# The token of each expert slot: by 64 indirect scatters into DRAM and five loads back, or by one-hot matmuls

## The chip, the core and the metric

One NeuronCore of a Trainium2 chip runs the whole kernel. The metric is the device time of one execution in microseconds (us), the median of several runs.

## What is computed

8 x 1024 tokens of width 512 go through a token-shift mixture of experts with hash routing, and the result is added to the input. Cut to what matters (B=8, T=1024, D=512, F=1024, E=16, N=8192, C=N/E=512):

```python
xprev = jnp.concatenate([shift_state[:, None, :], x[:, :-1]], axis=1)
xk = x + (xprev - x) * time_maa_k
xr = x + (xprev - x) * time_maa_r
e_idx = token_ids.reshape(N) * 5099 % E
pos = (rank of the token among those of its expert, in token order)
slot = jnp.where(pos < C, e_idx * C + pos, E * C)      # E*C: dropped
buf = jnp.zeros((E * C + 1, D)).at[slot].set(xk.reshape(N, D))
expert_in = buf[:E * C].reshape(E, C, D)
h = jnp.square(jax.nn.relu(jnp.einsum('ecd,edf->ecf', expert_in, w_key)))
expert_out = jnp.einsum('ecf,efd->ecd', h, w_value)
y = concatenate([expert_out, 0])[slot]                 # dropped tokens: 0
r = jax.nn.sigmoid(jnp.einsum('btd,ed->bte', xr, w_recept))
return x + r * y
```

## The kernel before, in words

**Numbers.** Every fp32 matrix product is made of three fp32r products: high part by high part, high by low, low by high. ScalarE casts to the high part (`xr_hi`, `xk_hi`, `wk_hi`, `wv_hi`, `h_hi`), and VectorE subtracts it from the value to get the low part (`xr_lo` and so on).

**Phase 1, receptance.** G=16 groups of 512 tokens, each in KD=4 slices of 128 of the contraction, give 64 chunks; chunk n = 4g+k is `receptance(g, k)` (line 865), 12 matmuls of 128x128 by 512 into four PSUM banks; the first three are `first_receptance` (line 845). For chunk n, ScalarE makes `mix` (`base_xr`, line 433), VectorE adds the shifted part (`mix_xr`, line 687), ScalarE casts `xr_hi` (`split_xr`, line 445), VectorE makes `xr_lo` (`split_xr`, line 693), and TensorE waits for `s_rlo`. `mix` has five slots; `base_xr(n)` waits for the low part of chunk n-5. At the end of a group ScalarE makes the four `sigmoids(g)` (line 452), which SyncE stores into `gates` in DRAM. From group 3 on they stand in ScalarE's order behind its work of chunk 4g+3, so what follows them there waits until TensorE has finished chunk 4g+3. VectorE's loop (line 768) counts with r; iteration r mixes up to chunk r+5 and splits chunk n=r+4.

**Routing.** In the iterations of VectorE that `DVE_ROUTE` lists (line 82), `next(route)` runs the next piece of the generator `routing` (line 563): one-hot of the experts, running counts by a scan, off them the slot of each token; dropped tokens get the empty slots left over. TensorE adds counts over partitions in `count` (after chunk `PE_COUNT`=12) and `count_drops` (after chunk 22). Each piece that needs them waits on `s_count`. At the end each token has a slot number `slot_i` = 128 a + b. The inverse, which token a slot holds, is made by TensorE: VectorE makes one-hots of b (`oh_b`, four pieces), of a (`oh_a`), and of a times a code of the token (`oh_aw`); `invert` (line 894, after chunk 41) adds 64 products of 128x128 by 64 into `inv_ps`, the bits of which are the tokens; `spread` (line 903, after chunk 44) copies them with four matmuls to four quarters of partitions. VectorE makes of it `row_tok` (the token of each slot) and, in iteration 45, `row_pair` (line 678), the row numbers for the gathers of x and its shifted neighbour.

**Gathers.** GpSimd waits for `s_rows` (set by `row_pair`), then issues in this order: `gather_pairs(0)` (16 indirect gathers of 128 rows of 1 KB into `pair_even`), four `gather_cur(0, t)` (rows of x for the residual), waits for the last mix of phase 1, `gather_pairs(1)` into `pair_odd`, waits for all stores of the gates, `gather_gate(0, t)`, and then for each expert e `gather_pairs(e+2)`, its four result scatters into `out` and the next expert's gathers.

**Phase 2, experts.** For each expert VectorE transposes and mixes four slices `mix_xk(e, c)` (lines 711 to 716: two transposes, a difference, a multiply-add), ScalarE casts `xk_hi` (line 469), VectorE makes `xk_lo` (line 721). For expert 0 this is done in iterations r = 60 to 63 (`FIRST_XK`), and the first key weights are split in iterations 46, 49, 52, 55 (`FIRST_KEY`, line 698); for later experts it is done beside the expert ahead. `mix_xk(0, 0)` waits for all 16 gathers of `pair_even`. `up(e, m)` (line 912, m = 0 to 7) is 12 matmuls; `up(e, 0)` waits before each slice k for `wk_lo` and `xk_lo` of that slice. `down(e, t)` (line 930) is 24 matmuls. Then `result` (lines 739, 742) and the scatter (line 389).

The order of each engine is written out by hand; there is no scheduler. The memory of the routing tensors is used again by `wk_hi` and what follows it, so ScalarE's first split of a key weight (`split_weight(0)`, iteration 46) waits for `s_rows`.

Of the kernel before, what the change touches and what calls it, by code (L numbers as in the profile page):

```python
# [15 lines left out]
P = 128  # L16
# [8 lines left out]
JB = 2  # L25


def moe_token_shift(nc, x, pairs, xs_t, ids, maa_k, maa_r, w_recept_t, w_key, w_value, out, gates):
# [34 lines left out]
    JG = J // JB  # L63
# [9 lines left out]
    N_CONST = 7  # L73

    CODE_SHIFT = 23 - (J.bit_length() - 1)
    CODE_BASE = (127 - P // 2 + 6) * J
    assert J == 64
# [3 lines left out]
    PE_COUNT, PE_DROP, PE_INVERT, PE_SPREAD = 12, 22, 41, 44  # L81
    DVE_ROUTE = (6, 8, 14, 16, 18, 19, 24, 25, 26, 28, 29, 30, 32, 33, 34, 36, 37, 42, 45)
# [4 lines left out]
    with ExitStack() as ctx:  # L87
# [10 lines left out]
        ident = sb("ident", [P, P], F32)  # L98
# [4 lines left out]
        sigmoid_table = sb("sigmoid_table", [P, 1], F32)  # L103
        mask = sb("mask", [P, A], F32)
# [31 lines left out]
        with ExitStack() as routing:  # L136
# [67 lines left out]
        inv_ps = rt_bank[:, P:P + A]  # L204
        tok_ps = rt_bank[:, 2 * P:2 * P + Q * A]
# [21 lines left out]
        s_ident = sem("s_ident")  # L227
        s_table = sem("s_table")
        s_const = sem("s_const")
        s_index = sem("s_index")  # L230
# [4 lines left out]
        s_oh = sem("s_oh")  # L235
        s_inv = sem("s_inv")
        s_tok = sem("s_tok")
        s_spread = sem("s_spread")
# [6 lines left out]
        s_rlo = sem("s_rlo")  # L245
        s_R = sem("s_R")
# [16 lines left out]
        s_res = sem("s_res")  # L263

# [3 lines left out]
        def _(sp):  # L268
# [63 lines left out]
        def _(pool):  # L332
# [11 lines left out]
            pool.wait_ge(s_zero, 2)  # L344
# [3 lines left out]
            pool.wait_ge(s_zero, 3)  # L348
# [42 lines left out]

            pool.wait_ge(s_rows, 1)
# [31 lines left out]
        def _(act):  # L424
            def base_xr(n):
# [5 lines left out]
                if n >= MIX_SLOTS:  # L431
                    act.wait_ge(s_rlo, n - MIX_SLOTS + 1)
# [104 lines left out]
        def _(dve):  # L537
# [230 lines left out]
            for r in range(1 - KD, G * KD):  # L768
# [10 lines left out]
                if n < G * KD:  # L779
                    split_xr(n)  # L780
# [222 lines left out]
```

## Time and profile before

| | |
|---|---|
| median of 3 runs | 887.35 us (887.12 to 887.51) |
| profiled execution, its own time | 887.15 us |
| its span | 885.4 us |
| granted TensorE clock, mean | 0.999 |
| busy: TensorE, VectorE, GpSimd, ScalarE | 878.9, 732.4, 518.6, 418.1 us |
| DMA | 186.41 MB, mean 211 GB/s |

The profile shows one execution. The span is the time from the first to the last instruction in the trace; the device time is 1.75 us longer. "Busy" is the time in which at least one instruction of the engine runs. Times in rows are us from the span's start unless ns is said. PE is TensorE, PEld its weight loads, DVE VectorE, ACT ScalarE, POOL GpSimd, SP SyncE; a q behind the name is the engine's queue of instructions. GpSimd's DMAs have their descriptors made by the engine itself, so each takes time of it.

### The profile page before, as it was taken

Reading aid. Unit: us, or ns where it says so; the run is one execution under the profiler, and the core shown is the slowest. Engines: PE = TensorE matmul, PEld = TensorE weight load, DVE = VectorE, ACT = ScalarE, POOL = GpSimd, SP = SyncE. Lnnn points to the kernel's source line nnn. Section 1 sums busy time; section 2 is a strip of 40 time slices with the busy share of each in tenths; the row PEclk is TensorE's granted clock in tenths of the full one; section 3 lists DMA queues with packets and bytes.
Section 4 is the critical chain, followed back from the end, with each engine's and each line's share of the span. In section 5 each row is a group of like instructions: output and inputs, shape, how many; then the busy total and the mean of one; then the engine's idle time right before and its main releaser. Section 6 shows DMA issues by size and latency. Waiting matters only on the chain.

```text
span 885.4 us, 10907 instructions
## 1 busy us (share of the span) xinstructions
PE 878.9 (99%) x3920; PEld 723.9 (82%) x3920; DVE 732.4 (83%) x1019; ACT 418.1 (47%) x647; POOL 518.6 (59%) x468
## 2 busy tenths in 40 slices
PE   9999999999999999999999999999999999999997
PEld 6888888888888888888888888888888888888886
DVE  6786856879898989898989898989898988889862
ACT  7675667554444444444343434353535353535350
POOL 2000007677767677767676777677767776772411
PEclk9999999999999999999999999999999999999999
DMA  8765558775848484848484858575757575765521
GB/s 279 272 226 188 181 189 298 242 237 168 277 157 280 147 289 140 296 135 294 142 290 148 282 161 272 166 263 172 261 176 252 185 249 195 233 198 171 172 91 47
DMA packets 74054, 186.41 MB, mean 211 GB/s; under 512 B 11792, under 2 KB 12304, under 8 KB 74000
## 3 DMA queue, kind: packets, MB, share of 16 engines
q1 hardware_dynamic: 46064, 101.67, 35.7%
q0 software_dynamic: 27648, 83.91, 27.5%
q8 instruction: 31, 0.51, 0.3%
q14 instruction: 23, 0.19, 0.1%
q10 hardware_dynamic: 288, 0.13, 0.1%
HBM read 152.11 MB, written 33.55 MB: 210 GB/s over the span
## 4 chain that ended last, share of the span: by engine, by line
PE 99%; issue 1%; POOL 0%; DVE 0%; POOLq 0%
PE acc L835 32%; PE acc L837 32%; PE acc L836 32%; PE acc L843 0%; PE acc L853 0%; PE acc L857 0%; PE acc L861 0%; PE rt_bank L899 0%; POOLq L87 0%; POOL out L389 0%; DVE gate L739 0%; DVE xrow L742 0%; POOL warm L335 0%; PE rt_bank L907 0%; PE rt_bank L886 0%
## 5 line engine op out<-in xcount | busy, mean ns | idle before, releaser
L382 POOL DMA_INDIRECT pair_even<-pairs,row_pair x128 | 140.0, 1094 | 165.3 <-DVE row_pair L678 126.6
L475 ACT ACTIVATE hid<-acc 128x512 f32<-128x512 f32 x128 | 76.8, 600 | 266.0 <-PE acc L837 266.0
L835 PE MATMUL acc<-xk_hi,wk_hi 128*128 128x512 f32 x512 | 199.5, 390 | 0.0
L837 PE MATMUL acc<-xk_hi,wk_lo 128*128 128x512 f32 x512 | 199.4, 389 | 0.0
L836 PE MATMUL acc<-wv_lo,h_hi 128*128 128x512 f32 x512 | 199.3, 389 | 0.0
L837 PE MATMUL acc<-wv_hi,h_lo 128*128 128x512 f32 x512 | 199.2, 389 | 0.0
L835 PE MATMUL acc<-wv_hi,h_hi 128*128 128x512 f32 x512 | 199.2, 389 | 0.0
L836 PE MATMUL acc<-xk_lo,wk_hi 128*128 128x512 f32 x512 | 199.2, 389 | 0.0
L382 POOL DMA_INDIRECT pair_odd<-pairs,row_pair x128 | 139.4, 1089 | 43.4 <-issue 38.7
L389 POOL DMA_INDIRECT out<-xrow,row_tok x64 | 85.8, 1340 | 113.2 <-DVE xrow L742 103.7
L727 DVE TENSOR_TENSOR hid<-hid 128x512 f32<-128x512 f32 x128 | 88.4, 691 | 51.6 <-ACT hid L475 49.8
L837 PEld LDWEIGHTS acc<-xk_hi,wk_lo 128*128 128x128 f32 x512 | 96.1, 188 | 20.3
L836 PEld LDWEIGHTS acc<-xk_lo,wk_hi 128*128 128x128 f32 x512 | 96.1, 188 | 20.2
L835 PEld LDWEIGHTS acc<-wv_hi,h_hi 128*128 128x128 f32 x512 | 96.1, 188 | 20.1
L835 PEld LDWEIGHTS acc<-xk_hi,wk_hi 128*128 128x128 f32 x512 | 96.1, 188 | 20.0
L837 PEld LDWEIGHTS acc<-wv_hi,h_lo 128*128 128x128 f32 x512 | 96.1, 188 | 20.0
L836 PEld LDWEIGHTS acc<-wv_lo,h_hi 128*128 128x128 f32 x512 | 96.1, 188 | 20.0
L835 PE MATMUL acc<-wr_hi,xr_hi 128*128 128x512 f32 x244 | 95.4, 391 | 0.0
L837 PE MATMUL acc<-wr_hi,xr_lo 128*128 128x512 f32 x244 | 95.0, 389 | 0.0
L836 PE MATMUL acc<-wr_lo,xr_hi 128*128 128x512 f32 x244 | 94.9, 389 | 0.0
L364 POOL DMA_INDIRECT xrow<-x,row_tok x64 | 79.7, 1246 | 20.6 <-issue 18.6
L731 DVE TENSOR_TENSOR h_lo<-hid,h_hi 128x512 fp32r<-128x512 f32 x128 | 88.1, 688 | 1.4
(122 smaller groups left out, 1217.6 us busy)
## 6 DMA issues: line engine op xcount, KB each, us to landing
raw<-w_key SPq DMA_DIRECT2D x64, 512.0 KB, 4.3
raw<-w_value SPq DMA_DIRECT2D x64, 512.0 KB, 4.0
gates<-gate SPq DMA_DIRECT2D x64, 256.0 KB, 2.6
xT<-xs_t SPq DMA_DIRECT2D x63, 256.5 KB, 4.2
pair_even<-pairs,row_pair POOLq DMA_INDIRECT x128, 3.2
pair_odd<-pairs,row_pair POOLq DMA_INDIRECT x128, 3.1
xrow<-x,row_tok POOLq DMA_INDIRECT x64, 5.0
gate<-gates,row_tok POOLq DMA_INDIRECT x64, 4.4
```

The source lines that it names most:

```text
L364: pool.indirect_dma_start(dst, None, table, bass.IndirectOffsetOnAxis(rows[:, a:a + 1], 0)).then_inc(s, 16)
L382: pool.indirect_dma_start(pair[e % 2][:, i, :], None, pairs, bass.IndirectOffsetOnAxis(row_pair[:, a:a + 1], 0)).then_inc(s_pair[e % 2], 16)
L389: pool.indirect_dma_start(out, bass.IndirectOffsetOnAxis(row_tok[:, a:a + 1], 0), xrow[:, t, :], None).then_inc(s_scat[t], 16)
L475: act.activation(hid[:, n % H_SLOTS, :], acc[n % 4][:, :], ACT.Relu).then_inc(s_relu, 1)
L727: dve.tensor_tensor(h, h, h, ALU.mult).then_inc(s_sq, 1)
L731: dve.tensor_tensor(h_lo[:, n % KF, :], hid[:, n % H_SLOTS, :], h_hi[:, n % KF, :].bitcast(F32), ALU.subtract).then_inc(s_hlo, 1)
L835: pe.matmul(bank[:, :], hi, m_hi, start=first, stop=False)
L836: pe.matmul(bank[:, :], hi, m_lo, start=False, stop=False)
L837: return pe.matmul(bank[:, :], lo, m_hi, start=False, stop=last)
```

## The change

The inversion and the spread on TensorE go, with the one-hots. Each token's slot is turned into a place b*64 + a in a DRAM tensor of 8192 words. GpSimd scatters the token numbers there with 64 indirect DMAs of 128 words each, waits until all have landed, and issues four loads (`tok_q`, one for each quarter of the partitions) and one (`row_tok`) back. VectorE makes `row_pair` from `tok_q` in its iteration 52; the other ten pieces of the routing run in iterations 0, 1, 4 to 7 and 9 to 12, and TensorE's counts come after chunks 6 and 10. In chunks 4 to 16 GpSimd makes `xr_lo` in place of VectorE. The ids are loaded earlier, the identity is gone, `split_weight(0)` waits for `place`, and three routing operations have their memory laid out the other way round.

```diff
-    PE_COUNT, PE_DROP, PE_INVERT, PE_SPREAD = 12, 22, 41, 44
-    DVE_ROUTE = (6, 8, 14, 16, 18, 19, 24, 25, 26, 28, 29, 30, 32, 33, 34, 36, 37, 42, 45)
+    PE_COUNT, PE_DROP = 6, 10
+    DVE_ROUTE = (0, 1, 4, 5, 6, 7, 9, 10, 11, 12, 52)
+    POOL_LOW = range(4, 17)
...
+        slot_tok = nc.dram_tensor("slot_tok", (N, 1), I32, kind="Internal").ap()
...
+        def await_low(eng, n):
+            if n in POOL_LOW:
+                eng.wait_ge(s_rlo_pool, n - POOL_LOW.start + 1)
+            else:
+                eng.wait_ge(s_rlo, n + 1 - sum(i < n for i in POOL_LOW))
...
@@ sync
                 sp.dma_start(wr_raw[:, k, :], w_recept_t[k * P:(k + 1) * P, :]).then_inc(s_wrec[k], 16)
+                if k == 1:
+                    sp.dma_start(id_i, ids.rearrange("b (q j) -> (b q) j", j=J)).then_inc(s_ids, 16)
...
-            sp.dma_start(id_i, ids.rearrange("b (q j) -> (b q) j", j=J)).then_inc(s_ids, 16)
@@ gpsimd
-            pool.memset(ident[:, :], 0.0).then_inc(s_zero, 1)
-            pool.wait_ge(s_zero, 1)
-            pool.affine_select(out=ident[:, :], in_=ident[:, :], compare_op=ALU.not_equal, fill=1.0,
-                               base=0, pattern=[[-1, P]], channel_multiplier=1).then_inc(s_ident, 1)
...
-            pool.iota(code_i[:, :], [[1, J]], base=CODE_BASE, channel_multiplier=J).then_inc(s_const, 1)
-            pool.iota(index_b[:, :, :], [[1, P], [0, JB]], base=0, channel_multiplier=0,
-                      **small_ints).then_inc(s_index, 1)
+            pool.iota(tok_id[:, :], [[1, J]], base=0, channel_multiplier=J).then_inc(s_zero, 1)
...
+            for n in POOL_LOW:
+                g, k = divmod(n, KD)
+                pool.wait_ge(s_rhi, n + 2)
+                pool.tensor_tensor(xr_lo[:, g % 2, k, :], mix[:, n % MIX_SLOTS, :],
+                                   xr_hi[:, g % 2, k, :].bitcast(F32),
+                                   ALU.subtract).then_inc(s_rlo_pool, 1)
+            pool.wait_ge(s_zero, 3)
+            pool.wait_ge(s_place, 1)
+            for j in range(J):
+                pool.indirect_dma_start(slot_tok, bass.IndirectOffsetOnAxis(place[:, j:j + 1], 0),
+                                        tok_id[:, j:j + 1], None).then_inc(s_put[j % 4], 16)
+            for i in range(4):
+                pool.wait_ge(s_put[i], 16 * J // 4)
+            for q in range(Q):
+                lanes = slice(q * BLOCK, (q + 1) * BLOCK)
+                pool.dma_start(tok_q[lanes, :].rearrange("r (b a) -> r b a", b=Q),
+                               slot_tok.rearrange("(b r a) o -> r b (a o)", b=Q, r=BLOCK)).then_inc(s_tok, 16)
+            pool.dma_start(row_tok[:, :], slot_tok.rearrange("(p a) o -> p (a o)", p=P)).then_inc(s_tok, 16)
             pool.wait_ge(s_rows, 1)
             gather_pairs(0)
@@ scalar
                 if n >= MIX_SLOTS:
-                    act.wait_ge(s_rlo, n - MIX_SLOTS + 1)
+                    await_low(act, n - MIX_SLOTS)
...
                 if n == 0:
-                    act.wait_ge(s_rows, 1)
+                    act.wait_ge(s_place, 1)
...
-            act.wait_ge(s_ident, 1)
-            act.activation(sigmoid_table[:, :], ident[:, 0:1], ACT.Sigmoid)
+            act.wait_ge(s_warm, 1)
+            act.activation(sigmoid_table[:, :], warm[:, 0:1], ACT.Sigmoid)
@@ vector, routing
-                step(dve.tensor_tensor(prod[:, :, :], over(v["drop_rank"], E), over_j(empty_excl),
-                                       ALU.is_ge))
+                step(dve.tensor_tensor(prod_je, v["drop_rank"].unsqueeze(2).to_broadcast([P, J, E]),
+                                       over(empty_excl[:, :], J), ALU.is_ge))
...
-                step(dve.tensor_copy(a_b[:, :], v["a_i"]), False)
-                step(dve.tensor_copy(b_b[:, :], v["b_i"]))
-                yield
-                dve.wait_ge(s_index, 1)
-                for q in range(4):
...
-                    step(dve.tensor_tensor(oh_b[:, gs, :, :], by_group(b_b[:, js], P),
-                                           each_group(index_b[:, :, :], JG // 4), ALU.is_equal), q == 3)
-                    yield
...
-                dve.wait_ge(s_inv, 1)
...
+                dve.scalar_tensor_tensor(place[:, :], v["b_i"], A, v["a_i"], ALU.mult,
+                                         ALU.add).then_inc(s_place, 1)
                 step(dve.tensor_scalar(quarter_i[:, :], lane_i[:, :], BLOCK.bit_length() - 1, None,
                                        ALU.logical_shift_right))
...
+                step(dve.tensor_copy(quarter[:, :], quarter_i[:, :]))
+                yield
-                dve.wait_ge(s_spread, 1)
...
+                dve.wait_ge(s_tok, 16 * (Q + 1))
                 dve.tensor_scalar(row_pair[:, :].rearrange("p (a b) -> p b a", b=Q),
-                                  pair_bits[:, :].rearrange("p (b a) -> p b a", b=Q), float(Q),
+                                  tok_q[:, :].rearrange("p (b a) -> p b a", b=Q), float(Q),
                                   quarter[:, 0:1], ALU.mult, ALU.add).then_inc(s_rows, 1)
...
-                if n < G * KD:
+                if n < G * KD and n not in POOL_LOW:
                     split_xr(n)
@@ tensor
-                pe.wait_ge(s_rlo, k + 1)
+                await_low(pe, k)
...
-                pe.wait_ge(s_rlo, g * KD + k + 1)
+                await_low(pe, g * KD + k)
...
-            def invert():
-                pe.wait_ge(s_oh, 1)
...
-            def spread():
-                pe.wait_ge(s_tok, 1)
...
-                    for part, at in ((count, PE_COUNT), (count_drops, PE_DROP),
-                                     (invert, PE_INVERT), (spread, PE_SPREAD)):
+                    for part, at in ((count, PE_COUNT), (count_drops, PE_DROP)):
```

## Rows read from the trace of the kernel before

**Rows 1.** The page, part 1: busy us, share of the span, instructions.

```profile
PE 878.9 (99%) x3920; PEld 723.9 (82%) x3920; DVE 732.4 (83%) x1019; ACT 418.1 (47%) x647; POOL 518.6 (59%) x468
```

**Rows 2.** The waits, TensorE only: us in total, times, longest us.

```profile
PE acc L843 <- POOL warm L335: 1.4, 1, 1.4
```

**Rows 3.** The timeline, TensorE: start us, us, engine, line, operation [idle before].

```profile
120.73 0.39 PE L837 MATMUL acc<-wr_hi,xr_lo 128*128 128x512 f32 x1
120.96 2.11 PE L899 MATMUL rt_bank<-oh_aw,oh_b 128*128 128x64 bf16 x64
...
123.22 0.39 PE L836 MATMUL acc<-wr_lo,xr_hi 128*128 128x512 f32 x1
...
131.20 0.29 PE L907 MATMUL rt_bank<-slot_code,select 128*128 128x64 bf16 x4
```

**Rows 4.** The timeline at chunk 5 and at VectorE's iteration 12.

```profile
18.31 0.61 ACT L445 CAST xr_hi<-mix 128x512 fp32r<-128x512 f32 x1
...
19.12 0.68 DVE L693 TENSOR_TENSOR xr_lo<-mix,xr_hi 128x512 fp32r<-128x512 f32 x1
...
19.85 0.19 PEld L835 LDWEIGHTS acc<-wr_hi,xr_hi 128*128 128x128 f32 x1 [0.39 <-DVE xr_lo L693]
...
44.46 0.68 DVE L693 TENSOR_TENSOR xr_lo<-mix,xr_hi 128x512 fp32r<-128x512 f32 x1
```

**Rows 5.** The timeline in the first 7 us, GpSimd's set-up and a VectorE operation.

```profile
1.72 0.29 POOL L338 TENSOR_SCALAR_AFFINE_SELECT ident<-ident 128x128 f32<-128x128 f32 x1 [0.24 <-POOL ident L336]
...
4.46 0.91 DVE L755 SCALAR_TENSOR_TENSOR mix<-mix,maar,xT 128x256 f32<-128x256 f32 x2
...
4.80 0.29 POOL L350 TENSOR_SCALAR_AFFINE_SELECT tri<-tri 128x128 bf16<-128x128 bf16 x1
...
5.56 1.53 POOL L359 IOTA index_b<- 128x256 bf16 x1
```

**Rows 6.** Groups by line, 0 to 230 us: busy us, mean ns | idle before.

```profile
L639 DVE TENSOR_TENSOR oh_b<-b_b,index_b 128x2048 bf16<-128x2048 bf16 x4 | 4.9, 1218 | 0.0
...
L579 DVE TENSOR_TENSOR_SCAN cum<-segment,onehot 128x1024 f32<-128x1024 bf16 x1 | 2.3, 2286 | 0.0
```

**Rows 7.** GpSimd's DMAs: groups of 133 to 156 us and whole span, then the timeline.

```profile
L382 POOL DMA_INDIRECT pair_even<-pairs,row_pair x16 | 17.2, 1074 | 131.1 <-DVE row_pair L678 126.6 <-issue 4.6
...
L389 POOL DMA_INDIRECT out<-xrow,row_tok x64 | 85.8, 1340 | 113.2 <-DVE xrow L742 103.7 <-issue 9.4
...
133.66 1.33 POOL L382 DMA_INDIRECT pair_even<-pairs,row_pair  x1 [126.57 <-DVE row_pair L678]
...
153.78 1.63 POOL L382 DMA_INDIRECT pair_even<-pairs,row_pair  x1 [0.30 <-issue]
```

**Rows 8.** Tile row_pair, 100 to 232 us: ns min/median/max, first and last start.

```profile
L382 POOL DMA_INDIRECT pair_even<-pairs,row_pair x32: 945/958/1907, 133.7 to 215.5; - x32
...
DMA to landing us min/median/max: 2.7/3.8/6.1
```

**Rows 9.** The timeline at VectorE's iteration 52 and from there to expert 0.

```profile
153.36 1.23 DVE L698 TENSOR_TENSOR wk_lo<-raw,wk_hi 128x1024 fp32r<-128x1024 f32 x1
...
167.36 0.70 DVE L711 STREAM_TRANSPOSE prev_t<-pair_even 128x512 f32<-128x512 f32 x1
...
173.56 0.69 DVE L721 TENSOR_TENSOR xk_lo<-prev_t,xk_hi 128x512 fp32r<-128x512 f32 x1 [0.65 <-ACT xk_hi L469]
...
180.48 1.46 DVE L721 TENSOR_TENSOR xk_lo<-prev_t,xk_hi 128x512 fp32r<-128x512 f32 x2
...
183.10 0.39 PE L835 MATMUL acc<-xk_hi,wk_hi 128*128 128x512 f32 x1
```

**Rows 10.** The timeline's warm-up; then windows of 1 us: busy, PEclk, DMA.

```profile
1.39 4.02 PE L843 MATMUL acc<-warm 128*128 128x512 bf16 x9 [1.39 <-POOL warm L335]
...
880.00:881.00 1.00, 0.39 (x2) 0.00 (x0) 0.57 (x1) 0.00 (x0) 0.00 (x0) 1.00 0.00 0
...
884.00:885.00 1.00, 0.00 (x0) 0.00 (x0) 0.00 (x0) 0.00 (x0) 0.00 (x0) 0.50 0.38 148
```

More of the change, by code:

```diff
@@ L103, in moe_token_shift @@
         sigmoid_table = sb("sigmoid_table", [P, 1], F32)
+        tok_id = sb("tok_id", [P, J], I32)
+        place = sb("place", [P, J], I32)
+        tok_q = sb("tok_q", [P, Q * A], I32)
+        lane_i = sb("lane_i", [P, 1], I32)
+        quarter_i = sb("quarter_i", [P, 1], I32)
+        quarter = sb("quarter", [P, 1], F32)
         mask = sb("mask", [P, A], F32)
@@ L234, in moe_token_shift @@
         s_count = sem("s_count")
-        s_oh = sem("s_oh")
-        s_inv = sem("s_inv")
+        s_place = sem("s_place")
+        s_put = [sem(f"s_put{i}") for i in range(4)]
         s_tok = sem("s_tok")
-        s_spread = sem("s_spread")
         s_rows = sem("s_rows")
@@ L245, in moe_token_shift @@
         s_rlo = sem("s_rlo")
+        s_rlo_pool = sem("s_rlo_pool")
         s_R = sem("s_R")
@@ L616, in routing @@
                                        ALU.add, ALU.add))
-                step(dve.tensor_tensor(prod[:, :, :], over(v["drop_rank"], E), over_j(empty_excl),
-                                       ALU.is_ge))
+                step(dve.tensor_tensor(prod_je, v["drop_rank"].unsqueeze(2).to_broadcast([P, J, E]),
+                                       over(empty_excl[:, :], J), ALU.is_ge))
                 yield
-                step(dve.tensor_tensor(prod[:, :, :], prod[:, :, :], over_j(filled), ALU.mult))
+                step(dve.tensor_tensor(prod_je, prod_je, over(filled[:, :], J), ALU.mult))
                 yield
-                step(dve.tensor_reduce(v["slot_drop"], by_slots(prod), AX_X, ALU.add))
+                step(dve.tensor_reduce(v["slot_drop"], prod_je, AX_X, ALU.add))
                 yield
@@ L652, in routing @@
                 step(dve.tensor_tensor(mask[:, :].rearrange("p (e t) -> p e t", t=ST),
                                        slot_pos[:, :].unsqueeze(1).to_broadcast([P, E, ST]),
-                                       filled[:, :].unsqueeze(2).to_broadcast([P, E, ST]), ALU.is_lt),
-                     False)
-                yield
-                dve.wait_ge(s_ident, 1)
-                step(dve.tensor_copy(select[:, :, :, :],
-                                     ident[:, :].rearrange("p (b r) -> p b r", b=Q).unsqueeze(2)
-                                     .to_broadcast([P, Q, Q, BLOCK])), False)
@@ L662, in routing @@
-                dve.wait_ge(s_inv, 1)
-                step(dve.tensor_scalar(slot_bits[:, :], inv_ps[:, :].bitcast(I32), CODE_SHIFT, None,
-                                       ALU.logical_shift_right), False)
-                dve.tensor_copy(slot_code[:, :], inv_ps[:, :]).then_inc(s_tok, 1)
-                dve.wait_ge(s_tok, 1)
-                step(dve.tensor_scalar(row_tok[:, :], slot_bits[:, :], CODE_BASE, None, ALU.subtract))
+                                       filled[:, :].unsqueeze(2).to_broadcast([P, E, ST]), ALU.is_lt))
@@ L669, in routing @@
+                dve.scalar_tensor_tensor(place[:, :], v["b_i"], A, v["a_i"], ALU.mult,
+                                         ALU.add).then_inc(s_place, 1)
                 step(dve.tensor_scalar(quarter_i[:, :], lane_i[:, :], BLOCK.bit_length() - 1, None,
                                        ALU.logical_shift_right))
-                step(dve.tensor_scalar(quarter[:, :], quarter_i[:, :], float(-CODE_BASE * Q), None,
-                                       ALU.add))
+                step(dve.tensor_copy(quarter[:, :], quarter_i[:, :]))
@@ L673, in routing @@
                 yield
-                dve.wait_ge(s_spread, 1)
-                step(dve.tensor_scalar(pair_bits[:, :], tok_ps[:, :].bitcast(I32), CODE_SHIFT, None,
-                                       ALU.logical_shift_right))
+                dve.wait_ge(s_tok, 16 * (Q + 1))
                 dve.tensor_scalar(row_pair[:, :].rearrange("p (a b) -> p b a", b=Q),
-                                  pair_bits[:, :].rearrange("p (b a) -> p b a", b=Q), float(Q),
+                                  tok_q[:, :].rearrange("p (b a) -> p b a", b=Q), float(Q),
@@ L892, in count_drops @@
                           stop=True).then_inc(s_count, 1)
-            def invert():
-                pe.wait_ge(s_oh, 1)
-                for j in range(J):
-                    jg, i = divmod(j, JB)
-                    mm = pe.matmul(inv_ps[:, :], oh_b[:, jg, :, i], oh_aw[:, jg, :, i],
-                                   start=(j == 0), stop=(j == J - 1))
-                mm.then_inc(s_inv, 1)
-            def spread():
-                pe.wait_ge(s_tok, 1)
-                for b in range(Q):
-                    mm = pe.matmul(tok_ps[:, b * A:(b + 1) * A],
-                                   select[:, b, :, :].rearrange("p q r -> p (q r)"), slot_code[:, :],
-                                   start=True, stop=True)
-                mm.then_inc(s_spread, 1)
             def up(e, m):
```

48 lines of the change are left out of this document (4 added, 44 removed).

## The prediction

> **What bounds the kernel now.** I read the page's busy shares first: TensorE is busy 878.9 of 885.4 us and the next engine, VectorE, 732.4 [rows 1]. Then the list of waits for TensorE alone: it waits once in the whole execution, 1.4 us before its warm-up [rows 2]; its weight loads, which the list counts apart, waited 0.39 us more in front of chunk 5 [rows 4]. So two things only can move the time: matmuls that go, and new waits of TensorE, which nothing gives back later, since no gap is left behind them. The timeline comes next, in the four places that the change touches: the inversion and the spread on TensorE [rows 3], chunks 4 to 6 [rows 4], GpSimd's queue [rows 7, 8], and the hand-over from receptance to experts [rows 9]. "Chunk c" is the c-th twelve-matmul step of receptance; from chunk 5 at 19.85 to the first expert's first matmul at 183.10 there are 59 of them in 163.3 us [rows 4, 9], 2.73 us each once the removed matmuls are taken out.
>
> **Removed from TensorE.** The 64 inversion matmuls stand between 120.73 and 123.22. Of those 2.49 us the two matmul steps of 2.73/12 = 0.227 us that remain take 0.45, so 2.04 us go. The four spread matmuls are 0.29 us at most, partly overlapped; I take 0.22 [rows 3]. Sum: **-2.26 us**. The two counts stay and only change places.
>
> **Removed from VectorE, nothing gained.** One-hots (4.9 us for the first of three kinds), casts and the two waits inside receptance [rows 6]: TensorE never waited for them, so they are worth 0. For the same reason the inner order of the second reduction is worth 0.
>
> **Routing in chunks 4 to 16.** VectorE's first ten routing steps move from its iterations 6 to 36 to iterations 0 to 12 (iteration r prepares chunk r+4). The longest single piece is the scan, 2.29 us [rows 6]. In iteration 4 it now waits for the counts, which TensorE makes only after chunk 6, at about 25.9 (20.35 + 2 x 2.73); behind that wait stand the mixes for chunks 10 and later, which TensorE wants from 34 on: covered. Iteration 12's split ran at 44.46 before [rows 4]; eight small operations of about 0.2 us follow it, so `place` is ready at about 46. In its favour VectorE drops 13 splits of 0.68 us. If that cover went, each us of lateness would be a us of TensorE. The earlier load of the ids costs SyncE one issue of 0.43 us while it waits for a weight anyway: 0.
>
> **Low parts on GpSimd.** It did no operation with two inputs before. Bounds from its rows: a one-input select of 128 columns takes 286 ns, of which some 130 is fixed, hence 0.75 us for 512 columns; the dearest per column is the iota of 256 in 1.53 us, hence 3.05 for 512 [rows 5]. I take twice the select's slope, 0.13 + 2 x 0.62 = 1.37 us, as it is an ordinary stream like the select with a second input, and the iota has a pattern of its own. One place is exposed: `xr_hi` of chunk 5 is ready at 18.92, VectorE's low part came at 19.80 and TensorE went on at 19.85 [rows 4]. GpSimd would be done at 20.35: **+0.5 us**. At 0.75 us it would gain up to 0.15; at 3.05, above 2.73 a chunk, the 13 chunks would end about 5 us late. Does VectorE hold GpSimd up? A select took 286 ns with VectorE idle and 294 ns inside a two-input VectorE operation [rows 5]: no. The Trainium skill, GPSIMD Engine Reference (Key points), states contention of GpSimd with VectorE instructions that have two SBUF inputs. Were it a full lock-out, the low part of chunk 5 would wait for the scan and cost some 2.5 us in place of 0.5; that is a rival below.
>
> **Scatters and loads.** 64 scatters of 128 words, GpSimd's queue, from 46. A scatter of this size is not in the trace. An indirect gather cost 1074 ns + 0.30 of issue between 133 and 156, beside the same receptance work; the least is 0.95 + 0.30 = 1.25; the output's scatters of 2 KB rows, mean 1340, make 1.64 [rows 7, 8]. All have 128 rows, so I take the gather's 1.37 beside the same work. The last one starts at 46 + 63 x 1.37 = 132.3, lands 5 us later (I take it between the median and the longest landing of gathers, as it writes to DRAM) [rows 8], then five loads of about 1.4 us on the same queue and a landing of 3.8: `s_tok` complete near 147 (139 at 1.25, 165 at 1.64). VectorE asks for it in iteration 52, whose key split ended at 154.6 [rows 9], now 1.8 earlier: 152.8. So the wait itself costs 0, with 6 us of room; the pace at which it begins to cost is 1.46 us a scatter. The 8192 word writes meet the loads of x, which are issued groups ahead: 0.
>
> **The step that is moved past its cover.** `row_pair` leaves VectorE in iteration 52 instead of 45, at 153.3 instead of 133.4. Behind it, in GpSimd's order, are the 16 pair gathers of expert 0. Before, they started at 133.66 and 153.78 [rows 7] and VectorE took them up at 167.36 [rows 9]: some 10 us of slack hid them. Now the first starts at 153.6, the last 20.1 us later at 173.7, and it lands after 3.8 us (2.7 to 6.1) [rows 8]: 177.5. VectorE then needs its whole chain of four transposed and mixed slices and their low parts: 167.36 to 181.94 less 0.65 of idle, 13.9 us [rows 9], so the last low part stands at 191.4. TensorE would want it, 2.04 us into the first expert group, at 183.10 - 1.8 + 2.04 = 183.35. **+8.05 us**, in several gaps (1.3 us or so, 2.7, 2.8, then 0.1), since the slices come one by one. At the fastest pace (15 x 1.25, landing 2.7) it is 5.6; with a landing of 6.1, 10.4. ScalarE has its xk casts before the last sigmoids and follows within 0.7. Later gathers are late too, expert 1's pairs by about as much as TensorE itself is by then, and the low parts made of them belong to the next expert, some 20 us on: 0.
>
> **Clock.** TensorE's granted clock was 1.00 when it stopped at 880.39, and 0.50 (1.2 instead of 2.4 GHz) in 884 to 885, about 3.5 us later [rows 10]. The gaps above are shorter than that and broken by matmuls, so I take 0; a fall would cost about 2.5 us (a matmul of 0.23 then takes 0.45, as the warm-up's nine in 4.02 us did, for some 5 us) [rows 10].
>
> **Sum** against the profiled execution's 887.15 us (its span 885.4 plus 1.75; 0.2 below the median of 887.35): 887.15 - 2.26 + 0.5 + 8.05 = **893.4 us**. A measurement here can tell about 0.2%, 1.8 us, from no change.
>
> **The rivals.**
> (a) *The gathers are in time*, and only the matmuls count: 887.15 - 2.26 + 0.5 = 885.4, faster. It decides at pairs landed by 183.35 - 13.9 = 169.4, 8 us sooner than worked out. For it speaks only that VectorE might reach iteration 52 sooner; against it, that this iteration follows ScalarE's sigmoids of chunk 51, and no gather took less than 0.945 us and 0.30 of issue [rows 7, 8]. 5%; a half-way case that ends within 0.2%, 3%.
> (b) *Scatters too slow*, `s_tok` comes after 152.8: at 1.64 us each it comes at 165, 12 us late, and all of it adds to the gathers' lateness: 905.4. For it: word writes are far from any row. 11%. The Trainium skill, DMA: Bandwidth & Descriptors (Specifications), says that writes under 512 B become read-modify-write. In this kernel that would slow the landings, which have the 6 us of room, rather than the issues; no run here has shown it.
> (c) *The clock falls* in the gaps: 895.9. 10%.
> (d) *GpSimd locked out by VectorE* in chunks 4 to 16: 2.0 more, 895.4; decided by whether low parts of 1.4 us stretch past 2.7. 4%.
>
> **How the numbers follow.** The forecast has 67%, and by its own bounds (stall of 5.6 to 10.4, low part between gain and 1 us more) lies between 890.1 and 896.3. With (c) and (d) inside, and a mild form of (b) up to a lateness of 4 us, 890.0 to 899.5 holds 8 in 10. Faster 5%, same 3%, slower 92%.
>
> **What would show it.** Right: in the changed profile the chain of waits names VectorE's `xk_lo` before the first expert group, 6 to 9 us in sum between 181 and 192; no 64-matmul group; scatters at 1.25 to 1.45 us; `row_pair` near 153; VectorE idle from about 165 until the pairs land; from 192 on the same matmul pace as before. Wrong: TensorE with no wait there (then (a)), a wait of VectorE for the loads of `tok_q` (b), granted clock of 0.5 near 185 to 195 (c), waits in front of chunks 5 to 16 of more than 1 us (d).

## The result and the profile after

The changed kernel takes **898.63 us** (median of 6 runs, 898.30 to 899.46) against 887.43 before in the same comparison (6 runs, 887.12 to 888.18): 1.0126 times the time before, 95% interval 1.0113 to 1.0139. The forecast was 893.4, in a range of 890.0 to 899.5. The profiled execution of the changed kernel took 897.89 us, its span 896.1; that of before 887.15 and 885.4. So 10.7 us have to be found in the trace.

The page of the changed kernel, busy time of the engines [rows 1] and the granted clock in 40 slices:

```profile
PE 880.7 (98%) x3852; PEld 723.1 (81%) x3852; DVE 723.6 (81%) x992; ACT 417.0 (47%) x647; POOL 602.0 (67%) x547
...
PEclk9999999979999999999999999999999999999999
```

TensorE has 68 matmuls fewer (64 inversion, 4 spread) and is busy *longer*, and one slice shows a clock of 0.7. The waits, TensorE only (us in total, times, longest us), where before there was the warm-up's alone [rows 2]; a sixth, of 0.2, lies in the start:

```profile
PE acc L799 <- DVE xk_lo L685: 5.9, 3, 2.1
PE acc L807 <- POOL warm L324: 1.4, 1, 1.4
PE acc L799 <- ACT gate L456: 1.3, 1, 1.3
PE acc L799 <- POOL xr_lo L378: 1.0, 3, 0.6
PE rt_bank L855 <- DVE drop_total L609: 0.4, 1, 0.4
```

Two places, then: the first expert, and the early chunks. A matmul still runs while the next weight load waits, so the early losses are read better on the weight loads (the timeline, TensorE's weight loads, of the stretch 14 to 60 us; before, it held one wait for data, of 0.39 us [rows 4]):

```profile
20.09 0.19 PEld L799 LDWEIGHTS acc<-wr_hi,xr_hi 128*128 128x128 f32 x1 [1.00 <-POOL xr_lo L378]
...
23.31 0.19 PEld L799 LDWEIGHTS acc<-wr_hi,xr_hi 128*128 128x128 f32 x1 [0.62 <-POOL xr_lo L378]
...
26.59 0.19 PEld L799 LDWEIGHTS acc<-wr_hi,xr_hi 128*128 128x128 f32 x1 [0.31 <-POOL xr_lo L378]
...
38.20 0.10 PEld L855 LDWEIGHTS rt_bank<-drop_total,tri 128*128 128x128 bf16 x1 [0.85 <-DVE drop_total L609]
...
55.49 0.19 PEld L799 LDWEIGHTS acc<-wr_hi,xr_hi 128*128 128x128 f32 x1 [1.76 <-ACT gate L456]
```

The next two fences are the timelines of VectorE and of GpSimd in the same stretch:

```profile
15.08 1.28 DVE L569 CAST residue_b<-residue 128x16 bf16<-128x16 int32 x1
...
18.82 3.37 DVE L579 TENSOR_TENSOR_SCAN cum<-segment,onehot 128x1024 f32<-128x1024 bf16 x1
22.22 1.08 DVE L583 CAST totals<-cum 128x16 bf16<-128x16 f32 x1
...
34.33 2.01 DVE L600 TENSOR_REDUCE slot_keep<-prod 128x64 f32<-128x1024 f32 x1
```

```profile
15.04 1.29 POOL L378 TENSOR_TENSOR xr_lo<-mix,xr_hi 128x512 fp32r<-128x512 f32 x1 [9.35 <-ACT xr_hi L449]
18.63 4.63 POOL L378 TENSOR_TENSOR xr_lo<-mix,xr_hi 128x512 fp32r<-128x512 f32 x2 [2.30 <-ACT xr_hi L449]
...
35.15 1.30 POOL L378 TENSOR_TENSOR xr_lo<-mix,xr_hi 128x512 fp32r<-128x512 f32 x1 [1.57 <-ACT xr_hi L449]
```

They are read together. The cast of 16 columns ends at 16.36, when GpSimd's subtraction ends (16.33). The scan took 2.29 before [rows 6] and takes 3.37 now: it starts 0.19 into GpSimd's first subtraction and is longer by about what was left of that. GpSimd's second subtraction, that of chunk 6, starts at about 20.0 inside the scan and ends at 23.26, about 1.1 after the scan's end at 22.19, and the cast at 22.22 ends with it, at 23.30. Each engine's instruction stands still until the one that the other had begun is over. The reduction at 34.33 has one input and holds nobody up: the subtraction beside it takes its 1.30, and the reduction itself 2.01, where it takes 1.99 with no subtraction beside it (run e3 below).

Now the new route of the tokens. The tile `slot_tok` (the first two lines of its view: duration in ns min/median/max, first and last start), and in the last line its landings:

```profile
L387 POOL DMA_INDIRECT slot_tok<-tok_id,place x64: 963/967/1357, 52.9 to 134.4; - x64
L393 POOL DMA_DIRECT2D tok_q<-slot_tok x4: 548/568/637, 138.5 to 140.3; - x4
...
DMA to landing us min/median/max: 2.1/3.1/5.3
```

`place` was ready at 52.0, the 64 scatters ran at 81.5 / 63 = 1.29 us each, and the loads were issued by 141.4, 14 us ahead of `row_pair`. That step and what follows, in the timelines of VectorE and GpSimd, beside [rows 7, 8, 9]:

```profile
152.95 0.75 DVE L651 SCALAR_TENSOR_TENSOR mix<-xT,maar,mix 128x512 f32<-128x512 f32 x1 [4.53 <-ACT mix L437]
...
155.55 0.46 DVE L642 TENSOR_SCALAR row_pair<-tok_q,quarter 128x256 int32<-128x256 int32 x1
```

```profile
156.29 1.19 POOL L365 DMA_INDIRECT pair_even<-pairs,row_pair  x1 [14.91 <-DVE row_pair L642]
...
177.17 0.96 POOL L365 DMA_INDIRECT pair_even<-pairs,row_pair  x1 [0.30 <-issue]
```

```profile
180.06 0.71 DVE L675 STREAM_TRANSPOSE prev_t<-pair_even 128x512 f32<-128x512 f32 x1 [11.55 <-DMA pair_even<-pairs,row_pair]
...
185.57 0.68 DVE L685 TENSOR_TENSOR xk_lo<-prev_t,xk_hi 128x512 fp32r<-128x512 f32 x1
...
189.03 0.68 DVE L685 TENSOR_TENSOR xk_lo<-prev_t,xk_hi 128x512 fp32r<-128x512 f32 x1
...
192.49 1.46 DVE L685 TENSOR_TENSOR xk_lo<-prev_t,xk_hi 128x512 fp32r<-128x512 f32 x2
```

VectorE sat idle 11.55 us until the pairs had landed. GpSimd had been idle 14.91 us with the loads long issued: nothing in the new route of the tokens was late, only the iteration in which `row_pair` stands. TensorE at the same place, timeline and windows of the clock:

```profile
183.92 0.39 PE L801 MATMUL acc<-wr_hi,xr_lo 128*128 128x512 f32 x1
186.41 0.59 PE L799 MATMUL acc<-xk_hi,wk_hi 128*128 128x512 f32 x1 [2.10 <-DVE xk_lo L685]
...
189.86 0.77 PE L799 MATMUL acc<-xk_hi,wk_hi 128*128 128x512 f32 x1 [2.01 <-DVE xk_lo L685]
...
193.32 0.76 PE L799 MATMUL acc<-xk_hi,wk_hi 128*128 128x512 f32 x1 [1.84 <-DVE xk_lo L685]
```

```profile
185.00:186.00 1.00, 0.00 (x0) 0.00 (x0) 1.00 (x2) 0.31 (x1) 0.70 (x1) 1.00 0.53 168
186.00:187.00 1.00, 0.59 (x2) 0.52 (x3) 0.96 (x3) 0.31 (x1) 1.00 (x1) 0.80 0.43 135
187.00:196.00 9.00, 5.15 (x11) 3.11 (x11) 6.69 (x11) 3.19 (x6) 6.87 (x8) 0.50 0.39 114
196.00:197.00 1.00, 1.00 (x4) 0.79 (x3) 0.11 (x1) 0.75 (x2) 0.70 (x2) 0.58 1.15 410
```

Three gaps, one per slice, and after the first the granted clock (in a window's row the third number from the end) is 0.50 (1.2 GHz) for nine microseconds. The matmul after the last wait, the seventh of the expert, would have started at 183.92 + 7 x 0.227 = 185.51 and started at 193.32: 7.8 us late. From there to the 21st expert matmul at 198.26 are 14 steps in 4.94 us instead of 3.18: 1.8 us for the clock. The account of the two profiled executions:

| | us | forecast |
|---|---|---|
| start, up to chunk 3 | -0.4 | 0 |
| inversion and spread | -2.26 | -2.26 |
| early waits (chunks 3 to 63: 168.60 became 170.01, plus the 2.26) | +3.67 | +0.5 |
| late gathers, at full clock | +7.8 | +8.05 |
| clock | +1.8 | 0 |
| from the 21st expert matmul to the last (692.37 and 692.39) | 0.0 | 0 |
| sum | +10.6 | +6.3 |

### The profile page after: what moved, and what is told of

Same layout as the page of the kernel before. It is cut to its first block, busy times and chain, and to the rows that moved or that the text cites. A ratio compares the mean times of both kernels' runs of the same rounds, so it can differ in the third digit from the quotient of the medians.

```text
span 896.1 us, 10821 instructions
## 1 busy us (share of the span) xinstructions
PE 880.7 (98%) x3852; PEld 723.1 (81%) x3852; DVE 723.6 (81%) x992; ACT 417.0 (47%) x647; POOL 602.0 (67%) x547
## 4 chain that ended last, share of the span: by engine, by line
PE 89%; DVE 5%; issue 2%; POOL 2%; ACT 1%; DMA 1%; POOLq 0%; ACTq 0%; DVEq 0%
PE acc L799 29%; PE acc L801 29%; PE acc L800 29%; POOL pair_even L365 2%; DVE mix L651 1%; DVE cum L579 0%; DMA wr_raw<-w_recept_t 0%; DVE prev_t L680 0%; PE acc L817 0%; ACT mix L437 0%; DVE prev_t L678 0%; DMA pair_even<-pairs,row_pair 0%; DVE prev_t L675 0%; PE acc L821 0%; PE acc L825 0%
## 5 line engine op out<-in xcount | busy, mean ns | idle before, releaser
L372 POOL DMA_INDIRECT out<-xrow,row_tok x64 | 83.8, 1310 | 103.6 <-DVE xrow L706 92.6
L347 POOL DMA_INDIRECT xrow<-x,row_tok x64 | 76.3, 1193 | 25.8 <-issue 17.7
L651 DVE SCALAR_TENSOR_TENSOR mix<-xT,maar,mix 128x512 f32<-128x512 f32 x63 | 49.8, 794 | 52.8 <-ACT mix L437 52.6
```

The lines of the kernel that those rows point to most:

```text
L347: pool.indirect_dma_start(dst, None, table, bass.IndirectOffsetOnAxis(rows[:, a:a + 1], 0)).then_inc(s, 16)
L372: pool.indirect_dma_start(out, bass.IndirectOffsetOnAxis(row_tok[:, a:a + 1], 0), xrow[:, t, :], None).then_inc(s_scat[t], 16)
L651: dve.scalar_tensor_tensor(slot, xT[:, g % X_SLOTS, k, 0:C], maar[:, k:k + 1], slot, ALU.mult, ALU.add).then_inc(s_mix, 1)
```

## The experiments

The claims to test were: (1) the position of `row_pair` alone makes the late gathers, not the scatters; (2) GpSimd and VectorE hold each other up, with no shared data needed; (3) the early order of the routing costs something on its own; (4) the clock is a cost of its own. Rivals: a general slowing by 64 more DMAs, lateness that the new route of the tokens brings, and an early loss made by GpSimd's slower subtraction alone. "Phases" below are read off TensorE's timeline: the first from the start of chunk 3 to the start of the last matmul of chunk 63, the second from there to the 21st expert matmul. In profiled executions they were 168.60 and 4.76 us before, 170.01 and 14.34 after. The start ahead of chunk 3 differs between executions (chunk 3 at 13.91 in the changed kernel, 16.06 in e1, 16.42 in e2), so times in two runs are compared from a point of TensorE's own. Beside e1 to e4 the kernel before took 887.54 us, beside e5 to e8 886.97, beside e9 to e11 887.29.

**e1: `row_pair` two iterations earlier.**

```diff
-    DVE_ROUTE = (0, 1, 4, 5, 6, 7, 9, 10, 11, 12, 52)
+    DVE_ROUTE = (0, 1, 4, 5, 6, 7, 9, 10, 11, 12, 50)
```

> The changed kernel with its last routing step in VectorE's iteration 50 instead of 52, nothing else. Late-gather theory: row_pair comes at about 147.6 instead of 155.6, the last pair gather starts 8 us earlier (near 169) and lands near 172, the four xk slices are ready at 186, when TensorE wants the last. The three waits of TensorE before expert 0 (7.8 us with full clock) and the fall of the clock behind them (1.8 us) go: 889.0 us, 9.6 less than 898.6, with granted clock of 0.999. Rival (the time was lost to the 8192 word writes or to the DMA queues, and the waits only move): 895 us or more.

889.70 us (9 runs, 889.06 to 891.24), 1.0025 of before [1.0015, 1.0034]. 8.9 us are back by one number, where 9.6 were expected. `row_pair` ran at 149.19, the transposes at 174.51, TensorE has no wait for `xk_lo`, and the clock is 0.999. The phases: 169.98 (as after) and 5.07. All 64 scatters are still there, so their cost is none that can be seen.

**e2: low parts of chunks 4 to 16 back on VectorE**, and **e3: both edits.**

```diff
-    POOL_LOW = range(4, 17)
+    POOL_LOW = range(0)
```

> The changed kernel with all low parts made by VectorE (POOL_LOW empty), row_pair still in iteration 52. Contention theory: of the 3.7 us that TensorE loses in chunks 5 to 16 most comes from GpSimd and VectorE holding each other up while GpSimd subtracts (scan 3.37 instead of 2.29 us, a cast 1.28 instead of 0.18, GpSimd's subtractions up to 3.26 us instead of 1.28); without them VectorE's operations are back at their times of before and TensorE loses 0.4 to 1.5 us: 895.5 to 897 us. Rival (the routing is too dense for VectorE in any case, and the 13 subtractions of 0.69 us come on top): TensorE loses as much or more, 898.5 to 901 us.

> Both edits together: row_pair in iteration 50 and all low parts on VectorE. If the two costs are separate, the gains add: 886.0 to 887.5 us by the contention theory (about the kernel before, 887.4, or a little under it), 889 to 891 if VectorE is too full without GpSimd's help.

e2: 897.58 (4 runs, 897.18 to 898.77), 1.0109 [1.0095, 1.0124], just above what was expected. e3: 887.77 (11 runs, 887.02 to 890.01), 1.0003 [0.9994, 1.0012], also just above. The early phase is 167.91 in e3 against 169.98 in e1: with GpSimd making the low parts, 2.1 us more are lost in the profiled executions, 1.9 in the medians. In e2 taking them back brought 1.05 only; 0.5 us of what TensorE gained early it lost again in the gathers (14.88 us for the second phase against 14.34). With GpSimd out of it the scan takes 2.28 and the cast of 16 columns 0.17. What is left of the early loss, 167.91 - (168.60 - 2.26) = 1.6 us, is one wait that the forecast had not seen (e2, TensorE's weight loads, then VectorE):

```profile
26.30 0.19 PEld L799 LDWEIGHTS acc<-wr_hi,xr_hi 128*128 128x128 f32 x1 [1.65 <-DVE xr_lo L657]
```

```profile
21.93 2.28 DVE L579 TENSOR_TENSOR_SCAN cum<-segment,onehot 128x1024 f32<-128x1024 bf16 x1
...
24.90 0.74 DVE L651 SCALAR_TENSOR_TENSOR mix<-xT,maar,mix 128x512 f32<-128x512 f32 x1
25.56 0.69 DVE L657 TENSOR_TENSOR xr_lo<-mix,xr_hi 128x512 fp32r<-128x512 f32 x1
```

The weight load is that of chunk 6. Its cast was ready at 22.2 (21.59 + 0.61), but in VectorE's queue the scan, at the end of iteration 1, and the mix of chunk 7 stand ahead of its low part, which runs at 25.56. In the changed kernel GpSimd makes that low part, and the same scan reaches it through the hold: TensorE waits 0.62 us at 23.31. Its largest early wait, 1.76 at 55.49, is gone in e2 and e3, and the one at 38.20 falls from 0.85 to 0.26. So 2.1 and 1.6 split the loss between kernels; they are not two stretches of the changed kernel's trace. How much of the 2.1 is the hold and how much only GpSimd's slower subtraction (1.28 us for 0.69), no run separates; e8 shows that the hold alone can cost TensorE time.

**e4: the changed kernel, TensorE kept busy in the gaps** with products of zeros into a bank that nobody reads.

```diff
+                    if e == 0 and m == 0 and k < 3:
+                        for i in range((9, 11, 11)[k]):
+                            pe.matmul(rt_bank[:, :], warm[:, 0:P], warm[:, :], start=True, stop=True)
```

> The changed kernel with 9, 11 and 11 matmuls of a zero tile (bf16, 512 columns, into a bank nobody reads) ahead of TensorE's waits for the first three xk slices of expert 0. Clock theory: the granted clock stays at 1.00 from 184 to 197 and the 1.8 us of slow matmuls go: 896.8 us. The waits for VectorE themselves stay. Rival (the clock fall is paid inside the waits and costs nothing by itself): 898.6 us as before, or up to 1 us more where the fillers run past the slices.

897.20 (4 runs, 896.28 to 897.46), 1.0103 [1.0088, 1.0118]: 1.4 below the changed kernel, where 1.8 was expected. The clock stays at 1.00 throughout (184 to 198), and the second phase is 12.79 instead of 14.34, that is 1.55 us of the clock. Part of it goes again behind that phase, in a new wait (waits, TensorE):

```profile
PE acc L799 <- DVE h_lo L695: 0.9, 1, 0.9
```

From the 21st expert matmul to the last it is 693.55 instead of 692.39, so the two profiled executions differ by 0.4 us only (897.46 and 897.89). The clock is a cost of its own in the second phase, of about the size worked out; of the whole time, between 0.4 us (profiled executions) and 1.4 (medians) hangs on it.

**e5: low parts on VectorE, routing spread wider, `row_pair` in 49.**

```diff
-    PE_COUNT, PE_DROP = 6, 10
-    DVE_ROUTE = (0, 1, 4, 5, 6, 7, 9, 10, 11, 12, 52)
+    PE_COUNT, PE_DROP = 8, 12
+    DVE_ROUTE = (0, 5, 7, 8, 9, 10, 12, 13, 14, 15, 49)
-    POOL_LOW = range(4, 17)
+    POOL_LOW = range(0)
```

> A version meant to beat both: the changed kernel with all low parts on VectorE, the routing steps put into iterations where VectorE stood idle before (0, 5, 7 to 10, 12 to 15), the counts after chunks 8 and 12, and row_pair in iteration 49. If the early loss is only a matter of where VectorE has slack, TensorE's wait of 1.65 us before chunk 7 and the 0.6 us before expert 0 go, place comes at about 52, the 64 scatters end near 134 and the loads are there before iteration 49 (near 143): 885.0 to 885.6 us, which is the kernel before less its 2.26 us of inversion and spread. Rival (the tables only shift, and the scatters then come too late): 886.5 to 889 us, with a wait of VectorE for the loads.

889.86 (5 runs, 889.46 to 892.36), 1.0045 [1.0031, 1.0059]: the rival had the cause, and the time lies 0.9 above its range too. `place` came at 54.4, and now the scatters are the limit (VectorE's timeline):

```profile
146.22 0.47 DVE L642 TENSOR_SCALAR row_pair<-tok_q,quarter 128x256 int32<-128x256 int32 x1 [3.15 <-DMA row_tok<-slot_tok]
```

So the new route needs some 92 us from `place` to the loads' landing; that is what bounds how early `row_pair` can stand. The early phase is down to 167.14, but the second is 9.15: one gap of 2.43 us before the expert's seventh matmul, at 185.31, and behind it the clock falls here too (0.50 from 187 to 189).

**e6: the kernel before, `row_pair` alone late.** The tensors that it needs get memory of their own, and ScalarE's `split_weight(0)` waits for the spread, so that nothing else moves.

```diff
-    DVE_ROUTE = (6, 8, 14, 16, 18, 19, 24, 25, 26, 28, 29, 30, 32, 33, 34, 36, 37, 42, 45)
+    DVE_ROUTE = (6, 8, 14, 16, 18, 19, 24, 25, 26, 28, 29, 30, 32, 33, 34, 36, 37, 42, 52)
...
-                    act.wait_ge(s_rows, 1)
+                    act.wait_ge(s_spread, 1)
```

> The kernel before, inversion on TensorE and all, with row_pair alone moved from iteration 45 to 52 (its inputs kept in memory of their own, and the first key split waits for the spread instead of row_pair). Late-gather theory: three waits before expert 0, 7.5 to 8 us in sum at full clock, and 1.8 us of slow matmuls behind them: 897 us (896 to 898). Rival (the word writes, or the loads back, had a part in the late gathers): 890 to 894 us.

897.54 (4 runs, 897.05 to 898.08), 1.0119 [1.0103, 1.0134]: +10.6 us without a single scatter, and the clock falls here too (0.993). Its waits, TensorE:

```profile
PE acc L835 <- DVE xk_lo L721: 6.8, 3, 2.5
```

**e7: the kernel before, with the early routing and GpSimd's low parts, the rest left alone.**

```diff
-    PE_COUNT, PE_DROP, PE_INVERT, PE_SPREAD = 12, 22, 41, 44
-    DVE_ROUTE = (6, 8, 14, 16, 18, 19, 24, 25, 26, 28, 29, 30, 32, 33, 34, 36, 37, 42, 45)
+    PE_COUNT, PE_DROP, PE_INVERT, PE_SPREAD = 6, 10, 41, 44
+    POOL_LOW = range(4, 17)
+    DVE_ROUTE = (0, 1, 4, 5, 6, 7, 9, 10, 11, 12, 29, 30, 32, 33, 34, 36, 37, 42, 45)
...
```

> The kernel before with only the early part of the change: ids loaded earlier, the first ten routing steps in iterations 0 to 12, counts after chunks 6 and 10, GpSimd subtracting in chunks 4 to 16; inversion, spread and row_pair where they were. If the early loss of 3.7 us is made by this part alone (0.4 of it was there before): 890.8 us (890.2 to 891.5). If the scatters had a part in it: 889.5 or less.

890.56 (5 runs, 890.33 to 891.40), 1.0042 [1.0028, 1.0055]: +3.6. Together with e6 and the removed matmuls: 10.6 + 3.6 - 2.3 = 11.9, against 11.2 measured for the whole change. Both e6 and e7 came as expected.

**e8: the kernel before, with 20 subtractions of a scratch tile on GpSimd in chunks 20 to 39.** Nobody waits for them or uses their data.

```diff
...
+            for n in range(20, 40):
+                pool.wait_ge(s_rhi, n + 2)
+                pool.wait_ge(s_scr, n - 19)
+                pool.tensor_tensor(scratch[:, 1, :], scratch[:, 0, :], scratch[:, 1, :],
+                                   ALU.subtract).then_inc(s_scr, 1)
```

> The kernel before with 20 two-input subtractions of 128x512 fp32 on GpSimd, of a scratch tile that nobody else uses, one for each of chunks 20 to 39, when VectorE is 2 to 4 chunks ahead. Contention theory: with no data in common, VectorE's casts and two-input operations beside them get longer (a cast of 0.2 us up to 1.3, mixes of 0.75 us up to 1.7), GpSimd's subtractions vary from 1.28 to over 2 us, and the time stays at 887.5 (within 0.5) because VectorE is far enough ahead there. Rival (what stretched was a wait on data or a mark of the trace): VectorE's operations keep their 0.69, 0.75 and 0.2 us.

The groups of instructions of 70 to 130 us (busy us, mean ns | idle before):

```profile
L399 POOL TENSOR_TENSOR scratch<-scratch 128x512 f32<-128x512 f32 x14 | 26.0, 1854 | 17.6 <-ACT xr_hi L454 16.8
L696 DVE SCALAR_TENSOR_TENSOR mix<-xT,maar,mix 128x512 f32<-128x512 f32 x21 | 21.5, 1026 | 1.7 <-ACT mix L442 1.4
L702 DVE TENSOR_TENSOR xr_lo<-mix,xr_hi 128x512 fp32r<-128x512 f32 x22 | 19.4, 883 | 0.0
...
L633 DVE TENSOR_TENSOR slot_drop<-slot_drop,drop_rank 128x64 f32<-128x64 f32 x1 | 1.3, 1309 | 0.0
```

Without the scratch work the same low part takes 685 ns in that stretch, and the same mix 750:

```profile
L687 DVE SCALAR_TENSOR_TENSOR mix<-xT,maar,mix 128x512 f32<-128x512 f32 x21 | 15.8, 750 | 17.2 <-ACT mix L433 16.9
```

So the mutual hold is confirmed with no data in common. The expected time was missed: 890.95 (5 runs, 890.60 to 891.17), 1.0045 [1.0031, 1.0059], +4.0 where 887.5 was expected. I had taken it that VectorE's slack would swallow the stretching. It did not: of the 17.2 us that VectorE idled in front of its mixes 1.7 are left. What TensorE waits for is a bank that the sigmoids have to empty (waits, TensorE):

```profile
PE acc L844 <- ACT gate L461: 2.8, 2, 1.5
```

How a late mix gets there (timeline, ScalarE, of e8): a cast waits for a mix of VectorE, and the sigmoids, behind it in ScalarE's order, start late; TensorE goes on at 97.02, after 1.30 us of idle.

```profile
95.85 0.62 ACT L454 CAST xr_hi<-mix 128x512 fp32r<-128x512 f32 x1 [2.19 <-DVE mix L696]
96.38 2.05 ACT L461 ACTIVATE gate<-acc 128x512 f32<-128x512 f32 x4
```

The changed kernel has the same ahead of its wait at 55.49:

```profile
53.06 0.62 ACT L449 CAST xr_hi<-mix 128x512 fp32r<-128x512 f32 x1 [1.56 <-DVE mix L651]
...
54.84 1.57 ACT L456 ACTIVATE gate<-acc 128x512 f32<-128x512 f32 x3
```

**e9 and e10: low parts on VectorE, the scan moved from iteration 1 to 3, `row_pair` in 49 or 50.**

```diff
-    PE_COUNT, PE_DROP = 6, 10
-    DVE_ROUTE = (0, 1, 4, 5, 6, 7, 9, 10, 11, 12, 52)
+    PE_COUNT, PE_DROP = 7, 11
+    DVE_ROUTE = (0, 3, 5, 6, 7, 8, 9, 10, 11, 12, 49)
-    POOL_LOW = range(4, 17)
+    POOL_LOW = range(0)
```

> The changed kernel with low parts on VectorE, routing steps in iterations 0, 3, 5 to 12, counts after chunks 7 and 11 and row_pair in iteration 49. Theory: the scan stands where VectorE waited for ScalarE, so the 1.65 us before chunk 7 go; place comes near 49.7, so the loads have landed near 142, just before iteration 49 asks (about 142.9), and the xk slices are in time: 885.3 us (884.8 to 886), 1.7 to 2.2 under the kernel before. Rival (no cover that short holds: VectorE waits for the loads or TensorE for a chunk between 8 and 16): 886.5 to 888.5 us.

> The same with row_pair in iteration 50: 1.2 us later, no wait for the loads, but 0.5 to 1 us of waits before expert 0, as in the run that had both edits: 885.9 us (885.4 to 886.6).

e9 (49): **885.55** (11 runs, 885.09 to 886.08), 0.9979 [0.9970, 0.9988], faster than both kernels. e10 (50): 886.49 (11 runs, 885.90 to 887.36), 0.9990 [0.9981, 0.9999]. Both came as expected. In e9 the wait for chunk 6 is gone and the phases are 166.98 and 4.76: the second is that of before to the hundredth, the first is 168.60 less 1.62. What is left of waits beside the warm-up and the start (TensorE's weight loads):

```profile
PEld acc L799 <- ACT gate L456: 0.8, 1, 0.8
PEld acc L799 <- DVE xr_lo L657: 0.5, 1, 0.5
```

**e11: as e2, `row_pair` two iterations later**, to see the slope.

```diff
-    DVE_ROUTE = (0, 1, 4, 5, 6, 7, 9, 10, 11, 12, 52)
+    DVE_ROUTE = (0, 1, 4, 5, 6, 7, 9, 10, 11, 12, 54)
-    POOL_LOW = range(4, 17)
+    POOL_LOW = range(0)
```

> The changed kernel with low parts on VectorE and row_pair in iteration 54 instead of 52, which comes 4.05 us later in the trace. Late-gather theory: past the slack every us of delay is a us of time, less some 0.5 us because GpSimd issues faster where VectorE stands idle: 901.1 us (900.5 to 901.8) against 897.6 at 52 and 887.8 at 50. Rival (the cost is a fixed price of crossing into phase 2, the clock above all): 897.6 to 899 us.

899.54 (4 runs, 899.21 to 899.75), 1.0136 [1.0121, 1.0152]: 2.0 above e2, between what the two theories said, a miss for both. Iterations are not evenly spaced in VectorE's time. From `row_pair` to the last receptance matmul there are 184.32 - 155.95 = 28.4 us in e2 and 182.44 - 156.60 = 25.8 in e11: two iterations are 2.5 us here, about 1.27 each, as VectorE runs through 52, 53 and 54 in one go. From 52 back to 50 it is more: in e1 there are 186.04 - 149.19 = 36.85 us from `row_pair` to the last receptance matmul, in the changed kernel 183.92 - 155.55 = 28.37, so 8.5 us lie between, as the 4.53 us of idle behind the sigmoids of chunk 51 (the row at 152.95 above) are among them. The second phase grew by 17.73 - 14.88 = 2.85, of which one gather stretched to 2.92 us is a part; why the medians show only 2.0 stays open.

## Why the forecast went as it did, step by step

**Removed matmuls, -2.26.** Borne out: e9 has 1.23 us of early waits, 0.84 more than before, so its first phase should be 1.4 shorter (2.26 - 0.84), and is 1.6 shorter.

**Late gathers, +8.05, measured 7.8.** Mechanism and size were right, and e1 and e6 show that it is this step and no other. The two positions in it were each off by more: `row_pair` at 155.55, not 153.3, but TensorE itself was 2.85 us later than I had it (last receptance matmul at 183.92, not 183.10 - 1.8 - 0.23 = 181.07), and the one offset the other. That is half luck: neither was foreseen, but both follow from the early loss, as VectorE reaches iteration 52 only behind ScalarE's sigmoids, and these behind TensorE (the 4.53 us of idle at 152.95).

**Low parts and early routing, +0.5, measured +3.67.** This is the first step that failed. The one place that it priced, chunk 5, came out: its wait went from 0.39 to 1.00 us, 0.6 more where 0.5 was forecast. Two others it had at nothing. (i) "Does VectorE hold GpSimd up? ... no" rested on one select of 0.29 us inside a mix. The hold is there, and it goes both ways: I had asked only about GpSimd. It made 2.0 us, together with the slower subtraction itself (e1 against e3), and most of it where no low part is awaited: 1.76 us in front of a bank that late sigmoids had to empty. Rival (d), a lock-out worth 2.0 at 4%, had the size, though by another path: chunk 5's low part started 0.2 us *before* the scan and took 1.4 us, and it was the scan, the mixes and the small casts that stretched too. The Trainium skill, SBUF — State Buffer (Who interferes with whom), says of the port pair that VectorE and GpSimd share: whichever starts first keeps it for its whole instruction, and the other waits; VectorE's operations with two SBUF inputs contend in this way with a GpSimd operation that reads SBUF, its casts and `tensor_scalar` can, its reductions never. The trace agrees: the cast of 0.17 took 1.28, the scan 3.37 instead of 2.29, and the reduction at 34.33 held nobody. The section that the forecast cited of the Trainium skill (GPSIMD Engine Reference, Key points) names this contention in a line; I gave it 4% against one row. (ii) The cover of the routing was read at iterations 4 and 12, the two with a wait in them, and not at iteration 1, where the longest operation stands in front of chunk 6's low part, with no slack built up yet. With the low parts on VectorE that is 1.6 us (e2, e3), gone in e9 with the scan two iterations later; in the changed kernel it comes through GpSimd.

**Clock, 0, measured 1.8.** The second step that failed. The gaps were shorter than the 3.5 us after which [rows 10] shows the low clock, and I took that as safe. But [rows 10] only say that it had fallen by then, not that less would not do: here it fell at about 186.6, just after the first gap, which ended at 186.41. Rival (c) had priced it at 2.5.

**Scatters, 0.** Borne out, with 11 us of room where I had 6. `place` came at 52.0 instead of 46, its work being stretched and queued as above, but the pace was 1.29 (1.37 forecast) and a load took 0.57 of GpSimd instead of 1.4. The loads landed by about 144 (147 forecast), and were wanted at 155.5. Of rival (b) nothing came. The Trainium skill's rule on writes under 512 B (DMA: Bandwidth & Descriptors, Specifications) would show in the landings: their median is 3.1 us, against 3.8 for the gathers of 1 KB rows [rows 8], so no run here shows a price for it. e5 shows where the scatters begin to matter.

**The sum.** 8.05 held, and 5.0 us came on top from two terms that were too small: 3.2 early and 1.8 from the clock. Each had its rival in the text, and the range held both together (893.4 + 2.5 + 2.0 = 897.9). That this is the profiled 897.89 is luck, as (d) had its 2.0 by another path and (c) 2.5 for 1.8. The chances listed the two as if one excluded the other, and gave both at once none. The low end of the recorded bounds, 890.1, comes out as 890.3 from its own terms (887.15 - 2.26 - 0.15 + 5.6).

## What to carry to other kernels

Before moving work to an idle GpSimd, look at what VectorE runs beside it: an operation of 1.3 us there can hold a cast of 0.17 us for as long, and the other way round. Place a step that releases a long chain by VectorE's own time and not by its iteration number: two iterations were 8.5 us where a wait for ScalarE lay between and 2.5 where none did. And when a gap of the bound engine is forecast, price the clock with it: three gaps, which made the first expert 7.8 us late, came with 1.8 us of slow matmuls.

## What was not expected of the hardware

- GpSimd and VectorE held each other up for whole instructions, even on tiles that they did not share (e8: a 64-column operation of some 0.22 us took 1.31, scratch subtractions 1.29 to 3.23; one of 1.28 to 1.29 is unhindered).
- GpSimd's subtraction of 128x512 fp32 takes 1.28 us when nothing holds it, near the 1.37 of the forecast.
- An indirect scatter of 128 single words takes the engine 0.97 + 0.30 us, no less than a gather of 128 rows of 1 KB (0.96 + 0.30).
- TensorE's granted clock fell to 0.50 just after a single gap of 2.1 us, before which the engine had been busy (the window 186 to 187 has 0.80 already), and was 0.50 to 196, with two more gaps of about 2 us in between. In e5, with one gap of 2.43 us there, it was 0.50 from 187 to 189 and 1.00 from 190 on.
